# The mask of a cross-attention: added by VectorE to the scores instead of multiplied in on TensorE

**Profiler page.** The page is one execution under the profiler, slowest core; times in us unless marked ns, Lnnn a source line. Parts: engine busy times, 40 slices in busy tenths (PEclk is TensorE's granted clock), DMA queues, the critical chain, the costliest instruction groups (busy, mean ns, idle before and its releaser), DMA issues. The chain is left out here.

```text
span 3600.3 us, 102011 instructions
## 1 busy us (share of the span) xinstructions
PE 3061.1 (85%) x42131; PEld 2157.6 (60%) x42131; DVE 1995.4 (55%) x3658; ACT 1267.0 (35%) x2392; POOL 456.5 (13%) x732
## 2 busy tenths in 40 slices
PE   6779999985599997888887759798898978877998
PEld 3367774434378885777755436453584557755776
DVE  3556665745555553555546659462433543337998
ACT  2346653220144443454424410230342332222332
POOL 2224330000000001333313420000000000000000
PEclk8889999995799998999996979799998989988999
DMA  2021113201121102111100002230002410002221
GB/s 71 2 72 51 51 45 130 82 16 16 26 72 47 47 12 63 41 39 40 41 10 15 2 31 88 83 118 9 25 3 85 134 54 3 2 7 78 80 80 72
DMA packets 115792, 174.64 MB, mean 49 GB/s; under 512 B 18802, under 2 KB 86962, under 8 KB 109106
## 3 DMA queue, kind: packets, MB, share of 16 engines
q1 hardware_dynamic: 115540, 170.94, 15.5%
HBM read 164.13 MB, written 4.68 MB: 47 GB/s over the span
## 5 line engine op out<-in xcount | busy, mean ns | idle before, releaser
L117 PE MATMUL banks<-x_high,w_high 128*128 128x512 f32 x800 | 318.5, 398 | 32.2 <-DVEq L1998 18.5
L272 POOL TENSOR_TENSOR diag<-sb_ident,rstd 128x512 f32<-128x512 f32 x68 | 70.7, 1039 | 1993.0 <-DVE rstd L309 1993.0
L117 PE MATMUL banks<-x_low,w_high 128*128 128x512 f32 x800 | 315.6, 394 | 0.0
L117 PE MATMUL banks<-x_high,w_low 128*128 128x512 f32 x800 | 315.0, 394 | 0.0
L1293 ACT ACTIVATE p<-banks,neg 128x257 f32<-128x257 f32 x512 | 201.1, 476 | 156.7 <-DVE neg L1344 156.7
L108 DVE TENSOR_TENSOR h_low<-h,h_high 128x512 fp32r<-128x512 f32 x232 | 159.2, 690 | 138.9 <-ACT h L1924 109.6
L232 ACT ACTIVATE sq<-cen 128x1024 f32<-128x1024 f32 x68 | 71.9, 1057 | 430.9 <-DVE cen L279 430.9
L1338 DVE COPY k_t<-banks 128x514 f32<-128x514 f32 x128 | 88.8, 694 | 200.2 <-PE banks L117 200.2
L117 PEld LDWEIGHTS banks<-x_high,w_high 128*128 128x128 f32 x800 | 152.8, 191 | 75.9 <-DVEq L1998 12.0
L1344 DVE TENSOR_REDUCE neg<-banks 128x2 f32<-128x514 f32 x256 | 165.5, 689 | 55.8 <-PE banks L1230 28.8
L117 PE MATMUL banks<-h_high,w_high 128*128 128x512 f32 x400 | 165.3, 413 | 16.7 <-DVE h_low L108 12.5
(11 more groups left out here) (434 smaller groups left out, 6880.6 us busy)
## 6 DMA issues: line engine op xcount, KB each, us to landing
gate<-scratch_gates SPq DMA_DIRECT2D x34, 1024.0 KB, 4.7
ctx<-in_ctx_t SPq DMA_DIRECT2D x128, 257.0 KB, 2.7
rows<-in_ctx SPq DMA_DIRECT2D x32, 1024.0 KB
w<-in_L_ffn_w SPq DMA_DIRECT2D x16, 512.0 KB, 5.5
q<-in_L_ffn_up_weights SPq DMA_DIRECT2D x7, 1024.0 KB, 4.7
q<-in_L_ffn_down_weights SPq DMA_DIRECT2D x7, 1024.0 KB, 4.6
w<-in_L_ffn_Wgu SPq DMA_DIRECT2D x18, 256.0 KB, 2.8
v_tail<-scratch_tails SPq DMA_DIRECT2D x8, 544.0 KB, 9.4
```

The costliest lines, as they stand in the source:

```text
L117: ins = pe.matmul(to, w, x, start=(n == 0), stop=(n == last))
L272: nc.gpsimd.tensor_tensor(diag[:, t % 2, :, :], bcast(core.ident[:, :], 4), bcast(rstd[:, 4 * t:4 * t + 4], P, 2), ALU.mult).then_inc(diag ...
```

**Timings so far.**

| what | value |
|---|---|
| time, median of 3 runs | 3594.12 us (3592.35 to 3594.74) |
| the profiled execution: time, span | 3602.09 us, 3600.3 us |
| first and last of the mask's products (L1230) | 203.8 us, 534.9 us |
| window 211 to 531 us: TensorE products busy | 303.73 us of 320 |
| the same window: VectorE, ScalarE, GpSimd busy | 217.93, 192.47, 123.67 us |
| the same window: granted TensorE clock | 0.99 |

**Computes.**

```python
def mha(q_in, k_in, qW, wW, oW, mask=None):
    q = (q_in @ qW).reshape(b, l, HEAD_DIM, N_HEADS)
    k = (k_in @ wW).reshape(b, m, HEAD_DIM, N_HEADS)
    s = jnp.einsum('bldn,bmdn->blmn', q, k)
    if mask is not None:
        s = jnp.where(mask, -1000000000.0, s)
    s = s / math.sqrt(HEAD_DIM)
    w = jax.nn.softmax(s, axis=2)
    x = jnp.einsum('blmn,bmdn->bldn', w, k)
    return x.reshape(b, l, HEAD_DIM * N_HEADS) @ oW
...
ca = mha(x, enc_output, q2W, w2W, o2W, mask=mask)
```

**Change tried.** The load spreads the mask's row over all 128 partitions, by one transfer instead of four. The one-row products are gone. VectorE adds the row to the scores and writes the sum to `p` in SBUF, takes the maxima from there, and ScalarE forms the exponentials in place. The scores' banks are free once the additions are done (`summed`), and the next mask row is asked for after the maxima instead of after the scores.

```diff
             def fetch_hidden(b, j):
                 if masked:
-                    for r in range(4):
-                        sp.dma_start(hid[j][r * S:r * S + 1, :], hidden[bass.ds(b, 1), :]).then_inc(hid_in[j], 16)
+                    sp.dma_start(hid[j][:, :], hidden[bass.ds(b, 1), :].broadcast_to([P, M])).then_inc(hid_in[j], 16)
...
-                    sp.wait_ge(scores_ready, START + 2 * r + j + 1)
+                    sp.wait_ge(topped, START + 2 * (2 * r + j + 1))
...
             def scores(b, j):
                 pe.wait_ge(padded, START + b + 1)
                 pe.wait_ge(k_ready, START + b + 1)
-                if masked:
-                    pe.wait_ge(hid_in[j], of_parity(b, j, 64))
+                if masked and (not isinstance(b, int) or b >= 1):
+                    pe.wait_ge(summed, START + 2 * b)
                 for c in range(KC):
                     for r in range(4):
                         rows = slice(r * S, (r + 1) * S)
-                        pe.matmul(banks[64 * c:64 * c + 64, r, 0:M],
-                                  q_pad[j][rows, c, :, :].rearrange("p h s -> p (h s)"), k_t[j][rows, c, :],
-                                  start=True, stop=False)
-                for c in range(KC):
-                    for r in range(4):
-                        to = banks[64 * c:64 * c + 64, r, 0:M]
-                        if masked:
-                            row = slice(r * S, r * S + 1)
-                            ins = pe.matmul(to, core.consts["ones"][row, 0:64], hid[j][row, :], start=False, stop=True)
-                        else:
+                        ins = pe.matmul(banks[64 * c:64 * c + 64, r, 0:M],
+                                        q_pad[j][rows, c, :, :].rearrange("p h s -> p (h s)"), k_t[j][rows, c, :],
+                                        start=True, stop=masked)
...
             def exps(b, j):
-                if not isinstance(b, int) or b >= 2:
+                if not masked and (not isinstance(b, int) or b >= 2):
                     act.wait_ge(tailed, START + b - 1)
                 for h in range(2):
                     act.wait_ge(topped, START + 2 * b + h + 1)
                     for r in range(2 * h, 2 * h + 2):
-                        ins = nc.scalar.activation(p[j][:, r, :], banks[:, r, 0:M], ACT.Exp, bias=neg[j][:, r:r + 1])
+                        ins = nc.scalar.activation(p[j][:, r, :], p[j][:, r, :] if masked else banks[:, r, 0:M], ACT.Exp,
+                                                   bias=neg[j][:, r:r + 1])
...
             def tops(b, j):
                 dve.wait_ge(scores_ready, START + b + 1)
+                if masked:
+                    dve.wait_ge(hid_in[j], of_parity(b, j, 16))
+                    if not isinstance(b, int) or b >= 2:
+                        dve.wait_ge(tailed, START + b - 1)
+                        dve.wait_ge(p_turned, START + b - 1)
                 for h in range(2):
-                    nc.vector.tensor_reduce(neg[j][:, 2 * h:2 * h + 2], banks[:, 2 * h:2 * h + 2, 0:M], AX, ALU.max,
-                                            negate=True).then_inc(topped, 1)
+                    two_rows = slice(2 * h, 2 * h + 2)
+                    s = banks[:, two_rows, 0:M]
+                    if masked:
+                        nc.vector.tensor_tensor(p[j][:, two_rows, :], s, bcast(hid[j][:, :], 2), ALU.add)\
+                          .then_inc(summed, 1)
+                        dve.wait_ge(summed, START + 2 * b + h + 1)
+                        s = p[j][:, two_rows, :]
+                    nc.vector.tensor_reduce(neg[j][:, two_rows], s, AX, ALU.max, negate=True).then_inc(topped, 1)
```

More of the change, by code:

```diff
@@ L39 @@
 class Core:
-    BANK = 30
+    BANK = 31
     def __init__(self, nc, ctx, dram):
@@ L1094, in cross_attention @@
         o_st = two("o_st", P, KC, S)
-        (block, loaded0, loaded1, hid0, hid1, tails_in, filled, padded, k_made, v_made, k_ready, v_ready, scores_ready,
+        (block, loaded0, loaded1, hid0, hid1, summed, tails_in, filled, padded, k_made, v_made, k_ready, v_ready, scores_ready,
          topped, exped, p_turned, pt_act, pt_dve, result_ready, tailed, added, inverted, owned, turned, stored, highs, lows, w_highs, w_lows, passed) = \
             mem.enter_context(phase(
-                core, "loaded0", "loaded1", "hid0", "hid1", "tails_in", "filled", "padded", "k_made", "v_made",
+                core, "loaded0", "loaded1", "hid0", "hid1", "summed", "tails_in", "filled", "padded", "k_made", "v_made",
                 "k_ready", "v_ready", "scores_ready", "topped", "exped", "p_turned", "pt_act", "pt_dve",
@@ L1221, in scores @@
                         rows = slice(r * S, (r + 1) * S)
-                        pe.matmul(banks[64 * c:64 * c + 64, r, 0:M],
-                                  q_pad[j][rows, c, :, :].rearrange("p h s -> p (h s)"), k_t[j][rows, c, :],
-                                  start=True, stop=False)
-                for c in range(KC):
-                    for r in range(4):
-                        to = banks[64 * c:64 * c + 64, r, 0:M]
-                        if masked:
-                            row = slice(r * S, r * S + 1)
-                            ins = pe.matmul(to, core.consts["ones"][row, 0:64], hid[j][row, :], start=False, stop=True)
-                        else:
+                        ins = pe.matmul(banks[64 * c:64 * c + 64, r, 0:M],
+                                        q_pad[j][rows, c, :, :].rearrange("p h s -> p (h s)"), k_t[j][rows, c, :],
+                                        start=True, stop=masked)
+                if not masked:
+                    for c in range(KC):
+                        for r in range(4):
                             row = slice(r * S, r * S + 2)
-                            ins = pe.matmul(to, rel[row, c, :, :].rearrange("p h s -> p (h s)"),
-                                            core.consts["key_at"][row, :], start=False, stop=True)
+                            ins = pe.matmul(banks[64 * c:64 * c + 64, r, 0:M],
+                                            rel[row, c, :, :].rearrange("p h s -> p (h s)"), core.consts["key_at"][row, :],
+                                            start=False, stop=True)
                 ins.then_inc(scores_ready, 1)
```

**After the run.** New time over old: 1.0117, so slower.

The changed kernel took 3633.85 us (median of 4 runs, 3629.43 to 3642.23) against 3593.23 us before: ratio 1.0117, 95% interval 1.0097 to 1.0137. It is slower by about 40 us. The profiled execution has a span of 3634.0 us.

What follows compares the result with a forecast made beforehand. TensorE was taken to set the old pace, 5.21 us a batch; a loop of 1.10 + 0.69 + 2.8 + 0.9 + 0.15, about 5.65 us, takes over: +0.44 us, 63 times, +28 us, giving 3622 us, 8 in 10 between 3607 and 3642.

Steps and rivals of the forecast that it cites:

- The main cause: In the masked cross-attention, the pace passes from TensorE to a loop through turn, copy, additions, reductions and exponentials: +0.44 us a batch.
- The size: Over the masked cross-attention's batches, +0.44 us a batch, 63 times, adds 28 us.
- the way from the turn to the first addition: In the masked loop, turn start to copy start takes 1.10 us and VectorE's copy of `pt` 0.69 us.
- all hand-overs: In the masked loop, passing work between engines takes 0.15 us.
- four operations in a row: On VectorE in the masked loop, two additions and two reductions take 2.8 us with small gaps, where 1.29 us stood.
- the second pair of exponentials with its start: In the masked loop, half of 1.57 us, with a start after its reduction, takes 0.9 us.
- The whole ring: In the masked cross-attention, the loop from one turn to the next sums to about 5.65 us a batch.
- TensorE sets the pace now, and the mask's products lie on its path: In the masked cross-attention, removing sixteen products, 0.64 us a batch, could give at most 41 us over 64 batches.
- the way to the faster side: VectorE's additions and reductions of about 0.5 us bring the masked loop to 4.9 us, about 3574 us; chance of faster 0.07.
- The operations' length: On VectorE in the masked stage, additions and reductions take 0.69 us each, from PSUM or SBUF, like their neighbours.

**Why the prediction was right, and where its terms were off.**

**The main cause: right.** The forecast was slower, 3622 us in 3607 to 3642, because the additions and the maxima behind them join a ring, a closed chain of dependent steps from one batch's turn of `p` to the next batch's (turn, next batch's scores, additions and maxima, exponentials, next turn), and this ring becomes longer than the old pace. The time was 3633.85 us. The ring measured 5.74 and 5.83 us from turn to turn in alternate batches, and the stage's pace went from 5.24 to 5.80 us a batch, 35 us over 63 batches. With the two maxima a batch taken out of the changed kernel it took 3595.26 us: the whole loss went, and the pace was 5.24 us again. With 0.57 us of products put back into the ring it took 3665.11 us, while two more multiplications a batch on VectorE, outside the ring, left it at 3634.87 us. With the new load alone the old kernel took 3599.19 us, not measurably more. So what costs is the place of the operations, not VectorE's load (82% in the stage).

**The size: low by a third.** Forecast +28 us, measured +40. The term that was too small is the way from the turn to the first addition. The prediction took it through VectorE's copy of the turned half, 1.10 + 0.69 us, with 0.15 us for all hand-overs. In the trace the first addition starts 2.01 us after the turn, and the step that releases it is not the copy but the scores, which TensorE forms only behind the turn: they start 1.02 us after it, and the addition 0.99 us after them in every batch from 245 to 500 us. The other terms held: four operations in a row 2.74 us (2.8 forecast), the second pair of exponentials with its start 0.94 us (0.9). The whole ring was forecast at 5.65 us, and the pace measured 5.80. The stage's start added about 2 us that the prediction did not have; the load alone, put into the kernel before, lengthened that start by 2.7 us.

**A step that failed: "TensorE sets the pace now, and the mask's products lie on its path", worth up to 41 us.** TensorE's products were busy for 303.73 of 320 us, yet with the mask's products taken away alone the kernel took 3597.47 us, no gain. What set the pace was a second ring: keys' products on TensorE, copy of the keys and own work on VectorE, copy of the result on GpSimd, then the low part of a later batch's context (which is multiplied as a high and a low part), which GpSimd's order puts behind that copy and the next keys' products need. From 245 to 500 us it takes 5.18 us a batch with the mask's products and without them, each of its steps equally long in both, and that is the pace of both kernels. In the kernel before, the keys' products start 53 to 54 ns after the end of the low part in each of 50 batches, so they wait for it. TensorE's own order was, by an estimate, 0.08 us a batch shorter. With GpSimd's order changed as well, so that the low part no longer waits for the result's copy, the kernel without products took 3561.86 us: there the gain of the products appears, 32 us, of which by the same estimate about 5 belong to the order; the order alone was not run. The forecast of the slowdown didn't rest on that step, since it compared the new ring with the old pace as read off the trace; the way to the faster side did. It put the time at 3574 us if VectorE's operations took 0.5 us, and at that length the second ring would have held the time near the old one; this was argued from the runs above and not run.

**The operations' length: right.** Additions from PSUM and SBUF took 688 ns, maxima from SBUF 689 ns. The Trainium skill, "VectorE: DVE Perf Modes", in the section on the perf-mode tier table, gives a reduction one rate only, whatever its source, and fp32 additions of two tensors the same; the trace agrees, moving the source from PSUM to SBUF bought nothing (689 ns either way).

**Busy share.** The Trainium skill, "Perfetto Trace Analysis", section "Identifying the Most-Contended Engine", warns that the busy share of matmuls is a poor measure of headroom. This case agrees: 95% busy, and 0.57 us a batch less work brought no time; what stood in the way here was the order of another engine. The weight loads, whose share that section names, with one other, as a better measure, were busy for 247.95 of the same 320 us, 77%.

**What to carry to other kernels.**

In a pipelined loop, list the rings (each the steps from an instruction to its own next turn, over every engine's order) and their lengths; the longest is the pace, however busy any engine is. Work moved from a nearly full engine to one with room costs its whole length if it lands in a ring with less slack than that. Before counting on a gain, find the ring that sets the pace now: a reader that starts the same 0.05 us after its buffer is ready in every batch is waiting for it, even if its engine is 95% busy and the list of waits is silent. Where the reader was held by its own engine's order here, the distance was 0.27 to 0.35 us. If every step round a ring is as tight, and the steps add up to the pace, it is the ring to shorten.

**What the runs showed of the hardware.**

- Two maxima in a row from PSUM took 1.29 us together, so about 0.60 us from start to start. In the alternating row a maximum starts 0.73 us after the addition that it reads, and an addition 0.60 us after the maximum before it, on which it doesn't depend. So a neighbour that waits for the one before it costs about 0.13 us more on VectorE here.
- Exponentials of 128x257 took 502 ns with the scores in SBUF, in place, against 476 ns from PSUM.
- The broadcast load moved 128.5 KB a batch instead of 4 rows of 1 KB, and landed in 3.4 us. It took the DMA engines' share in the stage from 0.20 to about 0.3 and the context's landing from 2.7 to 3.3 us, without a change of pace.
